# An attention and LoRA-MLP block: normalisation of the next rows on GpSimd, mixer stores and drain splits shared out anew

## The chip, the cores and the metric

One Trainium2 chip, one of its NeuronCores. The metric is the device time in microseconds (us), the median of several executions. The engines are called TensorE (PE in the profile, its weight loads PEld), VectorE (DVE), ScalarE (ACT), GpSimd (POOL) and SyncE (SP). SyncE only issues DMAs here.

## What is computed

A chain of three blocks in float32, for 16 sequences of 205 tokens (128 from a mixer, 77 of text) and width 1024:

```python
h = s4d_kernel(log_dt, C=x, B, inv_A_real, A_imag, 1024)   # (16, 128, 1024)
h = jnp.concatenate([h, txt], axis=1)                      # (16, 205, 1024)
h = h + attention(layernorm(h), Wqkv, Wo)   # 32 heads of 32, one shared k and v, ALiBi, causal
h = h + ffn(layernorm(h), base_W, base_b, router, A, B)    # base product + routed LoRA of 8 experts, rank 16
```

The layer norms have no weights: `(x - mean) / sqrt(var + 1e-5)`. A product in full float32 is made of three matmuls in a rounded format: each operand is split into a high part (ScalarE copies with rounding) and a low part (VectorE subtracts the high part from the original), and high x high, high x low and low x high are summed.

## The kernel before

It has three blocks, one after the other; at the end of a block all engines meet.

**The mixer** (`mixer_block`) makes the first 128 rows of every sequence in eight steps of 16 channels: VectorE and ScalarE make a table, TensorE multiplies, ScalarE copies PSUM to `Y` (L269), and the copy goes to DRAM (`h_dram`) in eight stores of 128 KB a step. SyncE issues all of them (L220), but in the last step only the first `SP_LAST` = 2; ScalarE issues the other six (L284). SyncE then waits until all stores have landed and loads the 128-row tiles of the first two sequences into `ht` (L224), which ends its part. VectorE meanwhile normalises their text rows (L405 to L417).

**Attention** (`attention_block`) works on eight pairs of sequences. A pair is one call of `body`, with nine slots of eight turns (72 turns); every engine walks through the same turns in its own program. In a slot TensorE does one of the nine products of the projections (`main_step`, L733; a turn is one of eight chunks of the contraction) and beside it, turn by turn, one head of a unit (a group of eight heads of one sequence): its scores (L702, L703), and for the unit before it the transposes of the probabilities (L711 to L713). Scores of a pair's units run from slot 5 to slot 3 of the next body; slot 4 has none. The work on a head goes around the engines: scores, then VectorE adds mask and takes the row minimum (`bias_head`, L926), ScalarE takes the exponential and its sum (L828), VectorE the reciprocal for four heads at a time (`recip`, L932, at turn 5 of a slot for the first half, and at turn 2 of the next slot for the second), GpSimd multiplies (L899: two instructions, "a product" below), TensorE transposes, VectorE copies to SBUF (`copy_turned`, L938), TensorE multiplies by the values (L724, L727). Scores and transposes have two PSUM banks each, so TensorE may be two heads ahead of VectorE. High and low parts of a projection are made in the slot behind it (L856, L966).

The rows of the next pair are loaded in slot 1 into the four tiles of `ht` (128, 77, 128, 77 rows of 1024). VectorE takes their statistics from turn 14 on (`ln_stats`, L983, L986), computes the reciprocal root in eleven chained steps (`ln_rstd`, turns 26 to 36) and applies the normalisation in place at turns 38, 39, 40 and 41 (`ln_apply`, L999, one tile each). Each apply raises `xn_ready`; TensorE waits for the fourth and turns the tiles, chunk by chunk, from slot 8 on (`turn_ln`, L748). Semaphore `chain` counts the linked steps, 23 a pair.

In the last pair and the drain behind it (a ninth `body` with no projections) the weights `Wo` and `B` are loaded in nine pieces and split in halves, in place of the projection weights, at the turns of `SPLIT_AT` on ScalarE (L873) and two turns later on VectorE (L1021); the last piece has turns 73 and 75, which are turns 1 and 3 of the drain. The drain also splits three tiles of the attention output (ScalarE L836; VectorE L942 in two halves, the first tile at drain turns 2 and 3) and multiplies them by `Wo` from drain turn 4 on (`out_step`, L795). The second half of that product needs all pieces split and comes at drain turn 12.

**The MLP** (`mlp_block`) goes over 26 tiles of 128 tokens. Its first two products are the attention output times `Wo` (`attn_out`, L1202, two PSUM banks); the second one waits until VectorE has added the first to the residual (L1314, L1315), and VectorE does that behind seven of the ten splits of the MLP weights (L1389), whose raw values come by DMA from `base_dram` (L1171). The attention tile is split whole: ScalarE L1271, VectorE L1328.

Of the kernel before, what the change touches and what calls it, by code (L numbers as in the profile page):

```python
# [27 lines left out]
KC = DM // 128  # L28
# [13 lines left out]
SLOTS = 9  # L42
BANKS = 3
GH = 8
# [57 lines left out]
RSQRT_LINKS = 1 + 3 * NEWTON  # L102
# [32 lines left out]
def mixer_block(nc, ctx, io, W):  # L135
# [48 lines left out]
    SP_LAST = 2  # L184
# [254 lines left out]
def attention_block(nc, ctx, io, W):  # L439
# [99 lines left out]
    SPLIT_AT = [GH * (n + 1) + 4 + 3 * h for n in range(WO_PIECES - 1) for h in range(2)] + [GH * SLOTS + 1, GH * SLOTS + 3]  # L539
# [52 lines left out]
    with nc.Block() as block:  # L592
# [293 lines left out]

        @block.gpsimd
        def _(pool):
            def body(p, first, last):
                for slot, main, sj, tj, aj in slots(p, first, last):  # L890
                    for unit, half in ((tj, 1), (sj, 0)):
                        if unit is None:
                            continue
                        q, j = unit
                        pool.wait_ge(recip_done, 16 * q + 2 * j + half + 1)
                        for t, (n, cols) in enumerate(((CH, slice(0, CH)), (TXT, slice(CH, CH + S)))):
                            w = P[0:n, j % 2, 4 * half:4 * half + 4, cols]
                            r = rden[0:n, j % 2, half, t, :].unsqueeze(2).to_broadcast((n, 4, cols.stop - cols.start))
                            lastp = nc.gpsimd.tensor_tensor(w, w, r, ALU.mult)  # L899
                        lastp.then_inc(probs_ready, 1)  # L900
# [14 lines left out]
        APPLY_AT, APPLY_EVERY = 38, 1  # L915
        CHAINS, TEXT_CHAINS = 8 + 4 + 1 + RSQRT_LINKS, 4 + 2

        @block.vector
        def _(dve):
# [82 lines left out]
            def body(p, first, last):  # L1002
                link = Chain(dve, chain, CHAINS * (p + 1) - TEXT_CHAINS if last is False else 0, const_ready)
                for slot, main, sj, tj, aj in slots(p, first, last):
                    for i in range(GH):
# [25 lines left out]
                        if last is False:  # L1031
# [6 lines left out]
                            for s in range(4):  # L1038
                                if turn == APPLY_AT + APPLY_EVERY * s:
                                    ln_apply(p + 1, s, link)  # L1040
# [24 lines left out]
def mlp_block(nc, ctx, io, W):  # L1065
# [57 lines left out]
    a_hi, a_lo, wo_done, wo_read = sem("a_hi"), sem("a_lo"), sem("wo_done"), sem("wo_read")  # L1123
    x_ready, biased = sem("x2_ready"), sem("h2_biased")
# [32 lines left out]
    with nc.Block() as block:  # L1157
# [38 lines left out]
        def _(pe):  # L1196
# [14 lines left out]
            def attn_out(t, par, n, between=None):  # L1211
                a = [w[:, par] for w in aT]
                pe.wait_ge(a_lo, t + 1)
                wait_count(pe, wo_read, t)
                three(wo_ps[0], n, a, wo, slice(0, 512), KC)
# [45 lines left out]
        def _(act):  # L1261
# [5 lines left out]

            def a_split(half_t, t, par, n):
# [14 lines left out]
            a_split(0, 0, 0, 128)  # L1283
# [23 lines left out]
        def _(dve):  # L1307
            v = nc.vector

            def residual_ln(t, par, half_t, n, link):  # L1310
# [13 lines left out]
                v.tensor_scalar(xn[0:n, :], x[0:n, :], mv[0:n, 0:1], rstd[0:n, 0:1], ALU.subtract, ALU.mult).then_inc(x_ready, 1)  # L1324

# [59 lines left out]
            att_lo(0, 0, 128)  # L1385
# [115 lines left out]
```

## Time and profile before

| | |
|---|---|
| median of 3 runs (lowest, highest) | 1586.72 us (1586.70, 1587.28) |
| the profiled execution | 1590.28 us, span 1588.5 us |
| busy share PE, DVE, ACT, POOL | 92%, 70%, 47%, 25% |
| mixer / attention / MLP, roughly | 0 to 154, 154 to 924, 924 to 1588 us |
| chain that ended last | PE 40% of the span, DMA 1%, VectorE, ScalarE and SyncE each 0% |
| longest wait of POOL L899 in all | 402.6 us, on the reciprocals of VectorE (L932) |

Busy time of a stage is compared between engines; a busy TensorE is near what it can do only where its waits are short. A timeline row gives start, duration, engine, line of the source and operation (out <- in), and in brackets how long the engine sat idle before it and what released it. The chain of work is followed back from the last instruction; here it reaches back only through the MLP to the start of that block, so attention has to be read from waits and timelines.

### The profile page before, as it was taken

To read this page: it belongs to the slowest core of one execution; us is meant where nothing else is said; L and a number is where in the kernel's file an instruction comes from. 1 tells how busy PE (TensorE), PEld (TensorE's weight loads), DVE (VectorE), ACT (ScalarE), POOL (GpSimd) and SP (SyncE) were. 2 spreads that over 40 slices of the span, in tenths; PEclk is the share of its full clock that TensorE was granted. 3 is DMA by queue.
4 is the path that set the end of the run, shared out by engine and by line. 5 is a ranking of instruction groups with operands and counts; after the bars stand their busy time and mean duration, and the time that the engine had idled before them with its cause. 6 is when DMAs were issued, how large, how long until landed. Compare 5 with 4: busy or idle time off the path is not lost. (4 is left out here: it accounts for less than half of the span.)

```text
span 1588.5 us, 28828 instructions
## 1 busy us (share of the span) xinstructions
PE 1454.7 (92%) x9700; PEld 1302.3 (82%) x9700; DVE 1119.1 (70%) x4187; ACT 743.7 (47%) x2642; POOL 402.1 (25%) x289
## 2 busy tenths in 40 slices
PE   0475899999999999999998979999999999999999
PEld 0475888888888788888887769999999999999888
DVE  8999689898988989898988755444444444444464
ACT  3595287887878687887887531111111111111101
POOL 0000154444445354444444400101010000000010
PEclk9988899999999999999999999999999999999999
DMA  9846555465636455465666251212121212121211
GB/s 293 280 99 139 99 81 114 65 128 85 121 59 120 85 81 116 66 129 80 132 149 120 88 198 40 80 40 79 40 79 40 79 40 79 40 79 40 70 49 41
DMA packets 107501, 152.51 MB, mean 96 GB/s; under 512 B 9060, under 2 KB 93412, under 8 KB 106456
## 3 DMA queue, kind: packets, MB, share of 16 engines
q1 hardware_dynamic: 105752, 150.27, 40.9%
q8 instruction: 60, 0.98, 0.3%
q10 hardware_dynamic: 1632, 0.79, 0.3%
q14 instruction: 57, 0.47, 0.1%
HBM read 73.90 MB, written 51.38 MB: 79 GB/s over the span
## 5 line engine op out<-in xcount | busy, mean ns | idle before, releaser
L828 ACT ACTIVATE P<-P,nmax 128x128 f32<-128x128 f32 (+1 forms) x1024 | 434.3, 426 | 95.2 <-DVE nmax L926 91.7
L899 POOL TENSOR_TENSOR P<-P,rden 128x512 f32<-128x512 f32 (+1 forms) x256 | 331.8, 1318 | 402.9 <-DVE rden L932 402.6
L926 DVE CUSTOM_DVE_ANT_0 P<-sc,mask 128x128 f32<-128x128 f32 (+1 forms) x1024 | 292.4, 323 | 71.3 <-PE sc L703 66.4
L733 PE MATMUL pr<-xT_hi,wq_hi 128*128 128x410 f32 x576 | 242.7, 421 | 0.7 <-DVE xT_lo L953 0.7
L938 DVE COPY PTR<-pt 128x282 f32<-128x282 f32 x512 | 221.1, 432 | 16.5 <-PE pt L713 15.4
L1202 PE MATMUL b<-w_hi,x2T_hi 128*128 128x390 f32 (+3 forms) x624 | 214.4, 344 | 1.0 <-DVE x2T_lo L1334 1.0
L1202 PE MATMUL b<-w_lo,x2T_hi 128*128 128x390 f32 (+3 forms) x624 | 212.5, 341 | 0.0
L1202 PE MATMUL b<-w_hi,x2T_lo 128*128 128x390 f32 (+3 forms) x624 | 212.0, 340 | 0.0
L1295 POOL TENSOR_TENSOR ht<-ht 128x1024 f32<-128x1024 f32 (+1 forms) x24 | 58.1, 2420 | 575.2 <-DVE ht L1324 575.2
L733 PE MATMUL pr<-xT_lo,wq_hi 128*128 128x410 f32 x576 | 201.3, 349 | 0.0
L733 PE MATMUL pr<-xT_hi,wq_lo 128*128 128x410 f32 x576 | 200.3, 348 | 0.0
L828 ACT ACTIVATION_READ_ACCUMULATOR P<-P,nmax 128x1 f32 (+1 forms) x1024 | 191.8, 187 | 0.0
L1266 ACT ACTIVATE x2T_hi<-x 128x512 fp32r<-128x512 f32 (+1 forms) x52 | 30.7, 591 | 294.4 <-PE x L1225 294.4
L711 PE MATMUL pt<-ident,P 128*128 128x128 f32 x512 | 144.5, 282 | 19.7 <-DVE PTR L938 18.9
L1202 PE MATMUL wo<-wq_hi,aT_hi 128*128 128x512 f32 (+1 forms) x368 | 147.5, 401 | 8.0 <-DVE aT_lo L1328 6.2
L1202 PE MATMUL wo<-wq_hi,aT_lo 128*128 128x512 f32 (+1 forms) x368 | 147.1, 400 | 0.0
L1202 PE MATMUL wo<-wq_lo,aT_hi 128*128 128x512 f32 (+1 forms) x368 | 145.9, 396 | 0.0
L703 PE MATMUL sc<-Ks,Qs 100*77 100x206 f32 x512 | 137.7, 269 | 0.0
L433 PE MATMUL mix_ps<-Q,X 128*128 128x128 f32 x512 | 70.3, 308 | 73.0 <-DVE Q L398 73.0
L433 PEld LDWEIGHTS mix_ps<-Q,X 128*128 128x128 f32 x512 | 69.2, 223 | 73.9 <-issue 73.9
L702 PE MATMUL sc<-Ks,Qs 100*128 100x128 f32 x512 | 125.8, 246 | 1.2 <-DVE nmax L926 1.1
L1202 PEld LDWEIGHTS b<-w_hi,x2T_hi 128*128 128x128 f32 (+1 forms) x624 | 116.5, 187 | 2.9 <-DVE x2T_lo L1334 1.2
(196 smaller groups left out, 2936.6 us busy)
## 6 DMA issues: line engine op xcount, KB each, us to landing
Qs<-q_hi SPq DMA_DIRECT2D x128, 205.0 KB, 4.8
ht<-h_dram SPq DMA_DIRECT2D x42, 512.0 KB, 3.6
Qs<-q_lo SPq DMA_DIRECT2D x64, 205.0 KB, 5.7
att_dram<-att SPq DMA_DIRECT2D x64, 205.0 KB, 2.9
at<-att_dram SPq DMA_DIRECT2D x25, 512.0 KB, 4.9
out<-ht SPq DMA_DIRECT2D x23, 512.0 KB, 2.6
h_dram<-Y SPq DMA_DIRECT2D x58, 128.0 KB, 3.1
h_dram<-in_txt SPq DMA_DIRECT2D x1, 4928.0 KB, 37.8
```

What stands on the lines that cost most here:

```text
L433: last = nc.tensor.matmul(out, x[:, step % 2, j].rearrange("p a c -> p (a c)"), Q[:, step % QRING, j, :], start=first, stop=not first)
L702: nc.tensor.matmul(bank[:, 0:CH], q[:, 0:CH], Ks[0:QR, g // 2, b, 0:CH], start=True, stop=True)
L703: nc.tensor.matmul(bank[0:TXT, CH:CH + S + 1], q[:, CH:S], Ks[0:QR, g // 2, b, :], start=True, stop=True).then_inc(scores_done, 1)
L711: nc.tensor.transpose(bank[:, 0:CH], src[:, 0:CH], ident[:])
L733: last = nc.tensor.matmul(out, w[a][:, i, cols], xT[x][:, i, :], start=(i == 0 and m == 0), stop=(i == KC - 1 and m == 2))
L828: last = nc.scalar.activation(P[rows, j % 2, i, cols], P[rows, j % 2, i, cols], ACT.Exp, scale=-1.0, bias=nmax[at], accum_out=den[at])
L899: lastp = nc.gpsimd.tensor_tensor(w, w, r, ALU.mult)
L926: lastv = v.tensor_tensor_reduce(P[0:n, j % 2, i, cols], sc[i % 2][0:n, cols], mask[0:n, m], 1.0, 3.0e38, ALU.add, ALU.min, nmax[0:n, j % ...
L938: v.tensor_copy(PTR[:, j % 2, i, :], pt[i % 2][:, 0:S + TXT]).then_inc(pT_copied, 1)
L1202: last = nc.tensor.matmul(bank[0:n, 0:cols.stop - cols.start], lhs[a][:, k, 0:n], w[b][:, k, cols], start=(start and k == 0 and m == 0), s ...
L1266: nc.scalar.activation(xT[0][:, 4 * half:4 * half + 4, 0:n], src, ACT.Copy).then_inc(xT_hi, 1)
L1295: nc.gpsimd.tensor_tensor(rows(t, par)[0:n, :], rows(t, par)[0:n, :], base_b[0:n, :], ALU.add).then_inc(biased, 1)
```

## The change

Four edits:

1. `ln_apply` of the next pair goes from VectorE (turns 38 to 41) to GpSimd, the same arithmetic on the same tiles in place. The four tiles stand at points of GpSimd's program given by `APPLY_AT`, as (slot, half): ahead of the place of the second-half product and of the first-half product of slot 5, and ahead of the first-half product of slots 6 and 7. Slot 5 has no second-half product. The first waits for the chain of VectorE.
2. The stores of the last mixer step are shared 5 (SyncE) to 3 (ScalarE).
3. The last two halves in `SPLIT_AT` go from turns 73 and 75 to 76 and 79.
4. The first attention tile of the MLP is split in two halves of four chunks, and TensorE's first product begins when the first half is there and waits for the second in its middle.

```diff
-    SP_LAST = 2
+    SP_LAST = 5
...
-    SPLIT_AT = [GH * (n + 1) + 4 + 3 * h for n in range(WO_PIECES - 1) for h in range(2)] + [GH * SLOTS + 1, GH * SLOTS + 3]
+    SPLIT_AT = [GH * (n + 1) + 4 + 3 * h for n in range(WO_PIECES - 1) for h in range(2)] + [GH * SLOTS + 4, GH * SLOTS + 7]
...
+        APPLY_AT = [(5, 1), (5, 0), (6, 0), (7, 0)]
+        CHAINS, TEXT_CHAINS = 8 + 4 + 1 + RSQRT_LINKS, 4 + 2
...
         @block.gpsimd
         def _(pool):
+            def apply_ln(p, s):
+                n = TILES[s][2]
+                if s == 0:
+                    pool.wait_ge(rows_ready, 3)
+                    pool.wait_ge(chain, CHAINS * (p + 1) - TEXT_CHAINS)
+                nc.gpsimd.tensor_scalar(ht[0:n, s, :], ht[0:n, s, :], mv[0:n, s, 0:1], rstd[0:n, s:s + 1],
+                                        ALU.subtract, ALU.mult).then_inc(xn_ready, 1)
+
             def body(p, first, last):
                 for slot, main, sj, tj, aj in slots(p, first, last):
                     for unit, half in ((tj, 1), (sj, 0)):
+                        if last is False and (slot, half) in APPLY_AT:
+                            apply_ln(p + 1, APPLY_AT.index((slot, half)))
                         if unit is None:
                             continue
...
-                            for s in range(4):
-                                if turn == APPLY_AT + APPLY_EVERY * s:
-                                    ln_apply(p + 1, s, link)
...
             def attn_out(t, par, n, between=None):
                 a = [w[:, par] for w in aT]
-                pe.wait_ge(a_lo, t + 1)
+                first = isinstance(t, int) and t == 0
+                if first:
+                    pe.wait_ge(first_lo, 1)
+                else:
+                    pe.wait_ge(a_lo, t + 1)
                 wait_count(pe, wo_read, t)
-                three(wo_ps[0], n, a, wo, slice(0, 512), KC)
+                three(wo_ps[0], n, a, wo, slice(0, 512), KC, between=(lambda: pe.wait_ge(a_lo, 1)) if first else None)
...
+            def a_first(half, done):
+                k = slice(half * KC // 2, (half + 1) * KC // 2)
+                nc.scalar.activation(aT[0][:, 0, k, :], at[:, 0, k, :], ACT.Copy).then_inc(done, 1)
...
-            a_split(0, 0, 0, 128)
+            act.wait_ge(a_loaded[0], 16)
+            a_first(0, first_hi)
+            a_first(1, a_hi)
...
+            def lo_first(half, ready, done):
+                k = slice(half * KC // 2, (half + 1) * KC // 2)
+                dve.wait_ge(ready, 1)
+                v.tensor_tensor(aT[1][:, 0, k, :], at[:, 0, k, :], aT[0][:, 0, k, :].bitcast(F32), ALU.subtract).then_inc(done, 1)
...
-            att_lo(0, 0, 128)
+            lo_first(0, first_hi, first_lo)
+            lo_first(1, a_hi, a_lo)
```

## Rows read from the trace of the kernel before

**Rows 1.** Busy time by stage: window, length, PE, PEld, DVE, ACT, POOL, clock, DMA, GB/s.
```profile
300.00:400.00 100.00, 96.47 (x788) 84.53 (x787) 87.66 (x428) 78.45 (x321) 46.02 (x36) 1.00 0.56 96
...
955.00:1500.00 545.00, 545.00 (x2858) 498.24 (x2858) 251.35 (x766) 58.95 (x126) 50.08 (x21) 1.00 0.17 58
```

**Rows 2.** Timeline, pair 1, slot 5: start, us, engine, line, operation, idle before.
```profile
282.19 0.22 PE L702 MATMUL sc<-Ks,Qs 100*128 100x128 f32 x1
...
283.08 0.80 DVE L999 TENSOR_SCALAR ht<-ht,mv,rstd 77x1024 f32<-77x1024 f32 x1
...
283.22 0.23 PE L702 MATMUL sc<-Ks,Qs 100*128 100x128 f32 x1
...
283.80 0.44 DVE L938 COPY PTR<-pt 128x282 f32<-128x282 f32 x1
...
284.30 0.33 PE L711 MATMUL pt<-ident,P 128*128 128x128 f32 x1 [0.74 <-DVE PTR L938]
...
285.21 0.23 PE L702 MATMUL sc<-Ks,Qs 100*128 100x128 f32 x1
```

**Rows 3.** Timeline of TensorE, slot 5 of the first pair.
```profile
196.73 0.33 PE L702 MATMUL sc<-Ks,Qs 100*128 100x128 f32 x1 [0.72 <-DVE nmax L926]
```

**Rows 4.** Timeline of GpSimd and of TensorE, pair 2, slots 6 to 8.
```profile
382.72 5.08 POOL L899 TENSOR_TENSOR P<-P,rden 128x512 f32<-128x512 f32 x4 [3.48 <-DVE rden L932]
...
390.15 2.56 POOL L899 TENSOR_TENSOR P<-P,rden 128x512 f32<-128x512 f32 x2 [2.35 <-DVE rden L932]
...
390.87 0.28 PE L711 MATMUL pt<-ident,P 128*128 128x128 f32 x1
...
397.09 0.53 PE L748 MATMUL pr<-ident,ht 128*128 128x128 f32 x4
```

**Rows 5.** Timeline of GpSimd, an operation with one tensor input.
```profile
163.61 0.87 POOL L906 CAST Ks<-crow 4x824 fp32r<-4x824 f32 x1 [8.44 <-DVE ht L999]
```

**Rows 6.** Costliest groups of the page: GpSimd's addition of 1,024 elements.
```profile
L1295 POOL TENSOR_TENSOR ht<-ht 128x1024 f32<-128x1024 f32 (+1 forms) x24 | 58.1, 2420 | 575.2 <-DVE ht L1324 575.2
```

**Rows 7.** Timeline of the end of the mixer, queues of SyncE and ScalarE.
```profile
138.69 6.12 SPq L220 DMA_DIRECT2D h_dram<-Y  x7
...
143.98 6.68 ACTq L284 DMA_DIRECT2D h_dram<-Y  x6
...
153.02 0.84 SPq L224 DMA_DIRECT2D ht<-h_dram  x2
```

**Rows 8.** Busy time by windows in the middle of those stores, columns as in rows 1.
```profile
146.00:148.00 2.00, 0.00 (x0) 0.00 (x0) 1.93 (x4) 0.00 (x0) 0.00 (x0) 1.00 0.87 132
```

**Rows 9.** Timeline of the drain, slot 0: VectorE, GpSimd and TensorE.
```profile
856.29 0.68 DVE L942 TENSOR_TENSOR xT_lo<-at,xT_hi 128x512 fp32r<-128x512 f32 x1
...
857.17 3.00 POOL L899 TENSOR_TENSOR P<-P,rden 128x512 f32<-128x512 f32 x2 [4.71 <-DVE rden L932]
...
857.83 0.93 DVE L1021 TENSOR_TENSOR wq_lo<-ht,wq_hi 128x512 fp32r<-128x512 f32 x1
...
858.68 2.04 DVE L942 TENSOR_TENSOR xT_lo<-at,xT_hi 128x512 fp32r<-128x512 f32 x1
...
860.77 0.80 PE L795 MATMUL pr<-wq_hi,xT_hi 128*128 128x512 f32 x1 [2.79 <-DVE xT_lo L942]
...
867.69 0.29 DVE L926 CUSTOM_DVE_ANT_0 P<-sc,mask 128x128 f32<-128x128 f32 x1 [1.84 <-PE sc L703]
```

**Rows 10.** Busy time by windows behind that wait, columns as in rows 1.
```profile
860.70:865.50 4.80, 4.72 (x17) 4.15 (x18) 3.46 (x19) 1.89 (x8) 1.35 (x2) 0.50 0.30 38
```

**Rows 11.** Timeline of the start of the MLP stage, ScalarE and TensorE.
```profile
924.11 2.00 ACT L1271 ACTIVATE aT_hi<-at 128x1024 fp32r<-128x1024 f32 x2 [6.97 <-PEq L592]
...
926.48 0.80 PE L1202 MATMUL wo<-wq_hi,aT_hi 128*128 128x512 f32 x1 [6.23 <-DVE aT_lo L1328]
...
941.49 0.48 PE L1202 MATMUL wo<-wq_hi,aT_hi 128*128 128x512 f32 x1 [1.80 <-DVE ht L1315]
```

**Rows 12.** The chain that ended last, at the same place: start, us, what.
```profile
938.79 0.96 DVE w_lo L1389
```

More of the change, by code:

```diff
@@ L914, in attention_block @@
         STATS_AT, RSTD_RATE = 14, 1
-        APPLY_AT, APPLY_EVERY = 38, 1
-        CHAINS, TEXT_CHAINS = 8 + 4 + 1 + RSQRT_LINKS, 4 + 2
         @block.vector
@@ L1123, in mlp_block @@
     a_hi, a_lo, wo_done, wo_read = sem("a_hi"), sem("a_lo"), sem("wo_done"), sem("wo_read")
+    first_hi, first_lo = sem("first_hi"), sem("first_lo")
     x_ready, biased = sem("x2_ready"), sem("h2_biased")
```

## The prediction, made before the changed kernel was run

> **What bounds the kernel now.** I first read busy time by stage. In a steady hundred microseconds of attention TensorE is busy 96.47 us and VectorE 87.66, and in the long MLP stage TensorE never pauses (545.00 of 545) [rows 1]. So TensorE sets the time in both, and the only thing to be won in attention is what TensorE loses waiting for an engine that is nearly full. Next I read the timeline at the place where the normalisation is applied. The reader is to see TensorE's head-by-head rhythm: score matmuls start at 282.19 and at 283.22, 1.03 us apart, and then only at 285.21, 1.99 us later. In between the transposes wait for VectorE's copy (L938, 283.80, ends 284.24), which stands in VectorE's queue behind an apply of 0.80 us (L999) [rows 2]. The stall is shown as 0.74, but the rhythm lost 1.99 - 1.03 = 0.96 us, and that is what I count. The same stall comes once in every later body with a next pair. The first body, which has no older pair's transposes, waits for a score bias instead, also just behind an apply: idle 0.72 [rows 3].
>
> **GpSimd applies (the main part).** Removed from VectorE: four instructions of 0.80 us in each of seven bodies. Two run in slot 4, which has no scores, and TensorE did not wait there. The other two sit in turns 40 and 41 beside bias, copy and q_lo. The copy that TensorE wanted at 283.56 (284.30 - 0.74) ended 0.68 us late. Both applies of slot 5 lie ahead of it, so it would end at least 0.80 us sooner and the wait is gone. What would be late next is the score matmul that VectorE itself waits for, which is TensorE's own pace. Gain: 7 x 0.96 = 6.7 us (I take the first body like the others). It can't be more than that by much; it can be down to 0 if some other wait takes the same place.
>
> Added to GpSimd: 28 instructions on 1,024 elements per partition with one tensor input. The trace shows no such one. Below stands the conversion of 824 elements, 0.87 us, so 1.06 ns an element and 1.1 us for 1,024 [rows 5]; above stands the addition of two 1,024-element tensors, 2.42 us [rows 6]. I take 1.1, the one-input row being the nearest in kind, and keep 2.42. s0 and s1 fall in GpSimd's long pause ahead of slot 5's product, and wait for the last link of the reciprocal root, which they follow as before. s2 goes between the two products of slot 6, which now run back to back from 382.72 to 387.80. The second of them is pushed to 388.9 (390.2 at 2.42), and TensorE turns its heads from 390.87. s3 comes behind the first product of slot 7, which starts at 390.15 and ends at 392.71, so it is done at 393.8 (395.1), and TensorE's first LN transposes start at 397.09 [rows 4]. So everything is hidden at either price. Without that cover an apply longer than 390.87 - 387.80 = 3.07 us would show once per body. The new chain wait stands at the head of GpSimd's queue with only slot 5's product behind it, and VectorE has finished that chain two turns earlier. Later stages have nothing of this.
>
> **Stores of the last mixer step.** ScalarE issues 3 of the 8 instead of 6, SyncE 5 instead of 2. ScalarE's six issues take 6.68 us from 143.98, so 1.11 each; SyncE's seven before took 6.12, so 0.87 each. SyncE then waits for all of them and issues the two loads of rows at 153.02 [rows 7]. Everything up to TensorE's first transposes hangs on those loads, so what the stores gain is gained whole. If issuing were the limit, five at 0.87 end at 148.3 instead of 150.66: 2.3 us won. But the DMA engines are 0.87 busy in the middle of it [rows 8], and the bytes stay the same. 13% free over the 9.0 us from 143.98 to 153.02 is 1.2 us, and I take a third, 0.4. The lower end is one store's place behind SyncE's older stores, -0.87. ScalarE has nothing else to do there.
>
> **Drain splits.** The two halves of the last Wo piece move from drain turns 1 and 3 to 4 and 7 on ScalarE, and two turns behind on VectorE. Now VectorE does that piece's first subtraction at 857.83 (0.93) and only then the second half of the attention rows' low part, at 858.68, taking 2.04 where the first half took 0.68. TensorE waits for it 2.79 us and starts the output product at 860.77 [rows 9]. With the Wo half gone, the attention half stands at 857.83. GpSimd's product runs beside it from 857.17 to 860.17, and the 2.04 ends just after that. The instruction that stood there, of the same shape, took 0.93, so I take 857.83 + 0.93 = 858.76 against 860.72: 1.96 us won. Ends: 0.0, if it waits until 860.17 and then takes 0.68 (860.85), and 2.2, if it takes 0.68 at once.
>
> The Trainium skill (SBUF — State Buffer, Who interferes with whom) says that a VectorE instruction with two SBUF inputs contends with a GpSimd instruction that reads SBUF, whichever comes second waiting until the first is done. By that rule the 2.04 is waiting, and the trace agrees: it ends 0.55 us behind the product. By that rule the moved half would also wait behind the product of turn 77 and take about 2.0 instead of 0.7, and the sum would be up to 0.2 us smaller.
>
> The moved halves: one lands at turn 78, where VectorE now idles 1.84 us before the next bias (867.69) [rows 9]. The other at turn 81 adds 0.68 to a full stretch and can cost up to 0.7. I take 0 for both. TensorE's clock is at 0.50, the 1.2 GHz level, from 860.70 to 865.50 after the waits; these 4.8 us cost 2.4 [rows 10]. If the fall stays away that is won too, +2.4. If the half clock begins and ends at the same moments, TensorE now spends 6.7 us in it, 3.4 lost instead of 2.4, so -1.0. I take 0, the fall as it is.
>
> **First piece of the MLP split in halves.** ScalarE's two copies take 2.00 us together, the low part follows, and TensorE starts at 926.48 [rows 11]. With half the copy and half the subtraction ahead of it TensorE starts some 1.0 us earlier. But its second product waits on nothing of that: it starts at 941.49, 1.80 idle, released by the residual, which VectorE does behind the weight split ending at 939.75, itself fed by a DMA [rows 11, 12]. TensorE is then merely idle 2.8 us instead of 1.8. Two extra small fixed costs on ScalarE and VectorE are hidden by the weight loads. Gain 0.
>
> **Sum.** 6.7 + 0.4 + 1.96 + 0 + 0 = 9.1 us. The profiled execution took 1590.28 us (span 1588.5), 3.56 above the median of the runs shown, 1586.72; the difference is carried over to the median: 1577.7.
>
> **The rivals.** (a) The half clock returns at the MLP's start. The idle of 2.8 us is as long as the 2.79 us in the drain, behind which TensorE stood at 0.50; the 1.80 of now did no harm [rows 9, 11]. For it: the equal length. Against: it is one fall behind one such wait, and nothing says that it always follows. At the drain's price, 2.4 us: 1580.1. Chance 0.18. (b) The attention stall goes only partly, because ScalarE's exponentials or the PSUM buffers hold TensorE at nearly the same turn. For it: VectorE is at 88%. Against: the copy is late by 0.68 us and the applies ahead of it are longer than that. Half of 6.7 back: 1581.1. Chance 0.12. (c) VectorE's saved time lies on no path and the stall stays; that is the change moving work and nothing else. Left are 0.4 + 1.96: 1584.4, within the bound of no change. Against it stands the copy directly behind the apply [rows 2]. Chance 0.05. (d) Slower: GpSimd's apply is long. Its place is s2 in slot 6, from 3.07 us on, and then s3, which must end by 397.09, 4.38 us after 392.71. Above some 4.4 us a body loses more than it and its share of the rest wins (3.07 + 9.1/7). At 5.7 us it would be 7 x (5.7 - 3.07) = 18 us lost: 1596. Both prices in the trace are well below, so 0.03.
>
> **How the numbers follow.** The forecast as summed has 0.62, with its bounds of clock and stores in it. About 0.2%, 3.2 us, can be told from no change. Forecast, (a) and (b) are faster: 0.92, less 0.02 for bad ends meeting. (c) and that make the same 0.07; (d) slower 0.03. The range goes down to the drain's fall staying away and 1 us more from the stores (1577.7 - 3.4 = 1574.3) and up to (b) with the stores' loss (1581.1 + 0.9 = 1582.0); (c) and (d) and both tails are left out.
>
> **What would show it.** Right: the transposes of turn 43 with no wait for the copy, and pairs about 0.96 us shorter; GpSimd's applies near 1.1 us; TensorE's first output product in the drain released 2 us earlier against its neighbours; the loads of rows issued a little before 153.0; an idle of about 2.8 us ahead of the MLP's second product with an unchanged start of it against the stage's start. Wrong: a wait of TensorE on GpSimd's product or on the applied rows, an apply above 3 us, a granted clock of 0.5 behind the MLP's first product, or a stall of TensorE of the same size at a neighbouring turn.

## The result, and the profile after

The changed kernel takes 1585.57 us (median of 20 runs, 1583.29 to 1587.97). The kernel before, 20 runs beside them, takes 1588.53 (1586.64 to 1590.89). The ratio is 0.9981 (95% interval 0.9975 to 0.9986), so some 3.0 us were won where 9.1 were forecast, and 1585.57 lies above the range. One part of the distance is the base: the three runs shown for the kernel before had a median of 1586.72, among the lowest of its values and 1.8 below the median of the 20. The sum set against the 20 runs would have said 1579.4. The other part, 6.1 us, is a step that failed.

The profiled execution of the changed kernel took 1585.24 us (span 1583.4). I read its views in the order of the prediction. First, busy time by windows, columns as in [rows 1]:

```profile
300.00:400.00 100.00, 96.59 (x788) 84.34 (x787) 84.88 (x420) 77.50 (x315) 65.43 (x43) 1.00 0.54 93
```

VectorE came down from 87.66 and GpSimd went up from 46.02 to 65.43. TensorE, which sets the time, has only 0.12 us more work done in the same hundred. So the work moved, and the time hardly did. The edits shift line numbers: in what follows L912 is the L899 of the kernel before (GpSimd's product), L897 the new apply on GpSimd, L943 the reciprocal (L932) and L949 the copy (L938). Next, the groups by line in attention (busy us, mean ns of one):

```profile
L912 POOL TENSOR_TENSOR P<-P,rden 128x512 f32<-128x512 f32 (+1 forms) x256 | 331.8, 1318 | 268.7 <-DVE rden L943 268.3
...
L897 POOL TENSOR_SCALAR ht<-ht,mv,rstd 128x1024 f32<-128x1024 f32 (+1 forms) x28 | 105.8, 3782 | 26.0 <-DVE rstd L113 26.0
```

An apply on GpSimd takes 3.78 us. I had taken 1.1 [rows 5] with 2.42 as the upper end [rows 6]. Then TensorE's waits (us in all, times, longest):

```profile
PE pt L711 <- DVE PTR L949: 14.1, 34, 1.2
...
PE pt L711 <- POOL P L912: 4.3, 7, 0.7
```

The transposes waited 18.9 us in 40 places for VectorE's copy before, and wait 14.1 in 34 now. But there is a new row: they wait 7 times, once per body with a next pair, for GpSimd's product. The timelines show both. At the old place (pair 1, slot 5, [rows 2]) TensorE's score matmuls now keep their rhythm of 1.03 us:

```profile
279.53 0.22 PE L702 MATMUL sc<-Ks,Qs 100*128 100x128 f32 x1
...
280.55 0.22 PE L702 MATMUL sc<-Ks,Qs 100*128 100x128 f32 x1
...
281.59 0.23 PE L702 MATMUL sc<-Ks,Qs 100*128 100x128 f32 x1
```

At the new one, GpSimd in pair 2, slots 6 and 7, as in [rows 4]:

```profile
380.00 2.56 POOL L912 TENSOR_TENSOR P<-P,rden 128x512 f32<-128x512 f32 x2 [3.53 <-DVE rden L943]
382.55 3.78 POOL L897 TENSOR_SCALAR ht<-ht,mv,rstd 128x1024 f32<-128x1024 f32 x1
386.29 5.08 POOL L912 TENSOR_TENSOR P<-P,rden 128x512 f32<-128x512 f32 x4
391.36 3.78 POOL L897 TENSOR_SCALAR ht<-ht,mv,rstd 77x1024 f32<-77x1024 f32 x1
```

and TensorE at the same place:

```profile
386.96 0.22 PE L702 MATMUL sc<-Ks,Qs 100*128 100x128 f32 x1
...
387.98 0.23 PE L702 MATMUL sc<-Ks,Qs 100*128 100x128 f32 x1
...
388.91 0.33 PE L711 MATMUL pt<-ident,P 128*128 128x128 f32 x1 [0.60 <-POOL P L912]
...
389.82 0.23 PE L702 MATMUL sc<-Ks,Qs 100*128 100x128 f32 x1
```

The two products of slot 6 ran back to back before. Now the third apply stands between them, the second product starts 6.29 us after the first (380.00 to 386.29) where it had been some 2.5 [rows 4], and TensorE, which wants that half's probabilities for its transposes, idles 0.60. As in [rows 2] the idle time is the smaller part of it: the score matmuls are 389.82 - 387.98 = 1.84 us apart instead of 1.02, so 0.82 is lost. What the first stall had cost is given back about two slots later. The fourth apply ends at 395.14 (391.36 + 3.78), just when TensorE wants the rows: its weight loads for the transposes of `turn_ln` waited 7 times for an apply, 1.2 us in all, its matmuls never.

The drain, as in [rows 9]:

```profile
854.79 3.00 POOL L912 TENSOR_TENSOR P<-P,rden 128x512 f32<-128x512 f32 x2 [4.71 <-DVE rden L943]
...
855.45 0.93 DVE L953 TENSOR_TENSOR xT_lo<-at,xT_hi 128x512 fp32r<-128x512 f32 x1
...
856.44 0.79 PE L795 MATMUL pr<-wq_hi,xT_hi 128*128 128x512 f32 x1 [0.55 <-DVE xT_lo L953]
...
859.20 2.56 POOL L912 TENSOR_TENSOR P<-P,rden 128x512 f32<-128x512 f32 x2 [1.41 <-DVE rden L943]
...
861.07 1.24 DVE L1032 TENSOR_TENSOR wq_lo<-ht,wq_hi 128x512 fp32r<-128x512 f32 x1
```

The second half of the attention tile's low part takes the 0.93 us of the forecast instead of 2.04, and TensorE idles 0.55 instead of 2.79. The moved half takes 1.24 and TensorE does not wait for it. The granted clock (windows, columns as in [rows 1]), first ahead of the output product in the kernel before:

```profile
854.00:858.00 4.00, 2.08 (x13) 1.31 (x12) 3.96 (x17) 4.00 (x14) 0.83 (x1) 1.00 1.08 150
858.00:860.70 2.70, 0.00 (x0) 0.00 (x0) 2.70 (x3) 1.63 (x7) 2.17 (x2) 0.62 1.13 177
```

and in the changed kernel:

```profile
853.00:856.40 3.40, 1.84 (x8) 1.26 (x8) 3.40 (x15) 3.21 (x13) 1.61 (x2) 0.64 1.08 180
856.40:859.00 2.60, 2.56 (x9) 2.27 (x10) 1.78 (x11) 1.57 (x7) 1.40 (x1) 0.50 1.10 143
859.00:861.00 2.00, 2.00 (x9) 1.71 (x9) 0.88 (x6) 0.94 (x4) 1.80 (x2) 0.56 0.34 44
861.00:863.00 2.00, 2.00 (x22) 0.92 (x22) 1.68 (x4) 1.10 (x5) 0.76 (x1) 1.00 0.00 0
```

The half clock (0.50, the 1.2 GHz level) still comes. But it does not begin behind the wait for the output product, as I had read it in [rows 10]. Before, it began inside that wait: a mean of 0.62 over 858.00 to 860.70 is a fall at about 858.65. In the changed kernel it began at about 854.0 (0.64 over 853.00 to 856.40), 2.5 us ahead of the output product and behind an idle stretch of TensorE from about 852.4 to 853.56. It lasts until about 860.8: 4.3 us behind the first output product, against 4.7 before. Last, the start of the MLP, as in [rows 11]:

```profile
919.60 1.15 ACT L1283 ACTIVATE aT_hi<-at 128x512 fp32r<-128x512 f32 x2 [6.98 <-PEq L592]
...
921.01 0.80 PE L1211 MATMUL wo<-wq_hi,aT_hi 128*128 128x512 f32 x1 [5.28 <-DVE aT_lo L1348]
...
936.45 0.48 PE L1211 MATMUL wo<-wq_hi,aT_hi 128*128 128x512 f32 x1 [1.91 <-DVE ht L1334]
```

TensorE starts 0.96 us sooner against the stage (1.41 us behind ScalarE's first copy instead of 2.37), and the second product still waits for the residual.

**The account by stages.** The table takes its marks from the timelines: TensorE's first transposes of attention (L748), its transposes of v in the first and in the last pair (L754, one slot of every body; behind the last of them no next pair is normalised), its first output product of the drain (L795), and ScalarE's first copy of the MLP. Its last row is the time at half clock behind the output product, by windows of 0.5 us. Columns are called by the first letters of the experiments' labels, below.

| us | before | after | e3 | f1 | f2 | f3 | f4 | e1 | e2 | g1 | g2 |
|---|---|---|---|---|---|---|---|---|---|---|---|
| start to first transposes | 163.59 | 162.18 | 161.55 | 161.72 | 161.72 | 163.25 | 162.00 | 161.40 | 162.03 | 161.12 | 161.94 |
| from there to v of the last pair | 660.08 | 659.12 | 659.83 | 659.79 | 661.39 | 659.49 | 654.43 | 654.16 | 653.33 | 654.66 | 652.92 |
| of that, from v of the first pair on | 623.61 | 623.71 | 623.35 | 623.33 | 623.35 | 623.36 | 619.08 | 619.05 | 617.94 | 617.83 | 617.53 |
| from v of the last pair to the output product | 37.10 | 35.14 | 35.13 | 37.11 | 35.11 | 37.07 | 35.11 | 35.11 | 35.09 | 35.11 | 35.15 |
| from there to the MLP's first copy | 63.34 | 63.16 | 63.00 | 63.59 | 64.11 | 62.76 | 63.47 | 63.40 | 62.88 | 63.89 | 62.75 |
| half clock in that piece | 4.7 | 4.3 | 3.9 | 5.2 | 6.4 | 3.4 | 5.0 | 4.8 | 3.7 | 6.0 | 3.4 |

In the changed kernel attention is 0.96 us shorter, the piece of the drain 1.96, the start 1.41 and all that follows 0.77 (727.73 to 726.96). That is 5.1 for this pair of executions. They stand 1.75 above and 0.33 below their medians, which takes it to the measured 3.0. The first row differs by more than two microseconds between executions in which nothing of it was changed, the second by up to 1.9 (f2 to f3). The third row shows that this scatter lies in the first pair: from its turn of v on, the kernel before, e3, f1, f2 and f3 agree within 0.3, and the changed kernel has won nothing there (623.71). The fourth row agrees within 0.1 among kernels with the same splits. The fifth follows the sixth: each microsecond of half clock costs 0.44 us (a line through the eleven columns misses none by more than 0.04), and when the half clock begins differs from execution to execution: in f1, whose drain is that of the kernel before, it began 5.0 us ahead of the output product, in the kernel before 2.1.

### The profile page after: what moved, and what is told of

The parts are those of the page before. It is cut to its first block and busy times, and to the rows that moved or that the text cites. A ratio compares the mean times of both kernels' runs of the same rounds, so it can differ in the third digit from the quotient of the medians.

```text
span 1583.4 us, 28837 instructions
## 1 busy us (share of the span) xinstructions
PE 1456.7 (92%) x9700; PEld 1303.6 (82%) x9700; DVE 1100.1 (69%) x4160; ACT 744.4 (47%) x2643; POOL 507.3 (32%) x317
## 5 line engine op out<-in xcount | busy, mean ns | idle before, releaser
L912 POOL TENSOR_TENSOR P<-P,rden 128x512 f32<-128x512 f32 (+1 forms) x256 | 331.8, 1318 | 268.7 <-DVE rden L943 268.3
L949 DVE COPY PTR<-pt 128x282 f32<-128x282 f32 x512 | 221.2, 432 | 27.4 <-PE pt L713 26.4
L711 PE MATMUL pt<-ident,P 128*128 128x128 f32 x512 | 144.6, 282 | 19.4 <-DVE PTR L949 14.1
```

Of the source, the lines that this page charges most:

```text
L711: nc.tensor.transpose(bank[:, 0:CH], src[:, 0:CH], ident[:])
L949: v.tensor_copy(PTR[:, j % 2, i, :], pt[i % 2][:, 0:S + TXT]).then_inc(pT_copied, 1)
```

## The experiments

**Where do the applies belong?** Theory A: GpSimd's apply is 3.78 us long by itself, and only the place between the two products of slot 6 costs anything. Rival B: VectorE's and GpSimd's shares collide wherever an apply stands. The first run moves the third and the fourth apply ahead of both products of their slots:

```diff
-        APPLY_AT = [(5, 1), (5, 0), (6, 0), (7, 0)]
+        APPLY_AT = [(5, 1), (5, 0), (6, 1), (7, 1)]
```

> The changed kernel with the third and fourth apply each one product earlier on GpSimd, at (6, 1) and (7, 1). Theory A (the gain in attention is lost because an apply of 3.78 us stands between the two back-to-back products of slot 6, and the second of these is then late for TensorE): GpSimd has a pause of 3.53 us ahead of the first product of slot 6, so the waits of TensorE on GpSimd's product (4.3 us in all) fall to under 0.5 us, the distance from pair to pair falls from 89.42 to about 88.6 us, and the kernel is 5 to 6 us faster than the changed one, a ratio to before of about 0.9945. Theory B (VectorE and GpSimd hold each other up wherever they run side by side, and the place does not matter): no change, ratio 0.998.

Measured: 1582.12 us (1580.16 to 1582.97) against 1588.29, ratio 0.9960 (0.9947 to 0.9974). GpSimd at the same place of pair 2:

```profile
372.54 2.56 POOL L912 TENSOR_TENSOR P<-P,rden 128x512 f32<-128x512 f32 x2 [2.14 <-DVE rden L943]
375.09 3.79 POOL L897 TENSOR_SCALAR ht<-ht,mv,rstd 128x1024 f32<-128x1024 f32 x1
378.84 5.09 POOL L912 TENSOR_TENSOR P<-P,rden 128x512 f32<-128x512 f32 x4
```

and TensorE's waits:

```profile
PE pt L711 <- DVE PTR L949: 14.4, 34, 1.2
...
PE pt L711 <- POOL P L912: 1.3, 1, 1.3
```

The apply now fills the 3.5 us that GpSimd idled ahead of the slot's products, is as long as before, and the products are only pushed by the quarter microsecond by which it overruns. Attention is 5.9 us shorter than before in the table (e1). Five pairs from the second's turn of v to the seventh's take 88.54 us each, against 89.40 in the changed kernel. So A holds, as to the place. In the total the version won some 3.3 us on the changed kernel by the two ratios, less than the 5 to 6 expected. The wait of 1.3 us that is left stands at 205.57, in the first body, where GpSimd begins its first apply only at 189.12, after 21.2 us of waiting for VectorE, and then works without a pause until 216.9.

The second run takes only two of the four away from VectorE, the last two, and puts them into slot 5, GpSimd's longest pause:

```diff
-        APPLY_AT = [(5, 1), (5, 0), (6, 0), (7, 0)]
+        APPLY_AT = [None, None, (5, 1), (5, 0)]
...
-                if s == 0:
+                if s == 2:
...
+                            for s in range(2):
+                                if turn == 38 + s:
+                                    ln_apply(p + 1, s, link)
```

> The changed kernel with the first two tiles applied by VectorE in slot 4, as before, and only the last two by GpSimd, in its long pause ahead of slot 5's product. Theory A: of the four applies on VectorE only the two in slot 5 cost TensorE anything, so this has the whole gain and no wait on GpSimd: no wait at turn 43, no wait on the product, pairs of about 88.6 us, ratio about 0.9945, the same as the kernel with the applies moved forward. Theory C (each VectorE apply costs TensorE, wherever it stands): about half of that gain.

Measured: 1579.94 us (1579.12 to 1582.02) against 1588.29, ratio 0.9948 (0.9935 to 0.9962), 8.3 us faster than before. This is the lowest median of the versions that compute everything, and I call it the best version below, although the ratio of f4 further down is the same. GpSimd's program in pair 2:

```profile
362.64 7.55 POOL L897 TENSOR_SCALAR ht<-ht,mv,rstd 128x1024 f32<-128x1024 f32 x2 [0.75 <-DVE rstd L113]
372.34 2.56 POOL L912 TENSOR_TENSOR P<-P,rden 128x512 f32<-128x512 f32 x2 [2.14 <-DVE rden L943]
378.42 5.08 POOL L912 TENSOR_TENSOR P<-P,rden 128x512 f32<-128x512 f32 x4 [3.53 <-DVE rden L943]
385.85 2.56 POOL L912 TENSOR_TENSOR P<-P,rden 128x512 f32<-128x512 f32 x2 [2.35 <-DVE rden L943]
```

The two long instructions end at 370.2, 2.1 us before the next product, and the products of slot 6 run back to back as in [rows 4]. TensorE waits for a product once, 0.2 us. The first two applies never stalled TensorE on VectorE, since slot 4 has no scores; the two that did are the two that were moved. Attention is 660.08 - 653.33 = 6.75 us shorter, near the forecast's 6.7 and got with half of the moved work. Of this, 5.67 us stand behind the first pair's turn of v, where the table hardly scatters; the rest is in the stretch that does, so that the agreement to 0.1 is in part luck (g1, with the same applies, won 5.4).

The third puts all four back on VectorE and keeps the other edits:

```diff
-        APPLY_AT = [(5, 1), (5, 0), (6, 0), (7, 0)]
+        APPLY_AT = []
...
+                            for s in range(4):
+                                if turn == 38 + s:
+                                    ln_apply(p + 1, s, link)
```

> The changed kernel with all four applies back on VectorE at turns 38 to 41; stores, drain and first MLP piece as changed. Theory A: the applies on GpSimd gain only 0.1 us a pair as they stand, about 1 us in all and 1 in the first pair less 1 in the last, so this is 0 to 2 us slower than the changed kernel and the rest of the change carries 2 to 3 us, ratio 0.998 to 0.999, pairs of 89.55 us. Theory B: the applies carry the gain of 3 us and the rest nothing, ratio 1.000.

Measured: 1586.52 us (1585.87 to 1587.25), ratio 0.9986 (0.9977 to 0.9995), or 2.2 us won where the changed kernel won 3.0. Attention is 659.83, within 0.3 of the kernel before. So of the 3.0 us that the whole change brought, about 2 come from the small edits. What is left for the large one, some 0.8 us, is not clear of noise: the two intervals overlap, and behind the first pair's turn of v this version is even 0.36 us shorter than the changed kernel. This run also had the long idle ahead of the MLP's second product that rival (a) asks for, 2.73 us, the first window below, with the clock at 1.00 in it and behind it:

```profile
934.30:937.00 2.70, 0.06 (x1) 0.00 (x0) 2.56 (x5) 2.30 (x4) 0.00 (x0) 1.00 1.06 398
937.00:941.00 4.00, 3.91 (x17) 3.21 (x18) 3.51 (x15) 0.06 (x1) 0.00 (x0) 1.00 0.58 164
```

Finally the third apply alone, to see whether the fourth had a part in it:

```diff
-        APPLY_AT = [(5, 1), (5, 0), (6, 0), (7, 0)]
+        APPLY_AT = [(5, 1), (5, 0), (6, 1), (7, 0)]
```

> The changed kernel with only the third apply moved one product earlier, to (6, 1); the fourth stays at (7, 0). If the third alone is what made TensorE wait (a product pushed from 387.80 by 3.78 us against a need at 390.87, as rival (d) of the prediction priced it), this has the gain of the kernel with both moved: waits on GpSimd under 2 us in all, ratio about 0.996. If the fourth matters as well (it ends 3.78 us behind the first product of slot 7, against 4.38 us of room), TensorE waits at its first transposes of rows in slot 8 and the ratio stays at 0.997 to 0.998.

Measured: 1581.56 us (1579.70 to 1582.43), ratio 0.9948 (0.9935 to 0.9962), the wait on GpSimd's product once, 1.3 us, as in the first run. The third apply alone decides; the fourth, between the first product of slot 7 and the second, costs nothing at 3.78 us (pairs of 88.53 us, as in the other two versions), as the bound of 4.38 in the prediction has it.

**Why 3.78 us?** A set of GpSimd instructions on a tile of its own at the start of the mixer, each waiting for the one before, twice over; the rest is the changed kernel:

```diff
+            for rep in range(2):
+                x = probe[:, 0:1024]
+                step(g.tensor_copy(x, x))
+                step(g.tensor_scalar(x, x, 1.0, None, ALU.mult))
+                step(g.tensor_scalar(x, x, 1.0, 1.0, ALU.subtract, ALU.mult))
+                step(g.tensor_scalar(x, x, c[:, 0:1], None, ALU.subtract))
+                step(g.tensor_scalar(x, x, c[:, 0:1], c[:, 1:2], ALU.subtract, ALU.mult))
...
+                step(g.tensor_tensor(x, x, x, ALU.mult))
+                step(g.tensor_tensor(x, x, c[:, 0:1].to_broadcast((128, 1024)), ALU.mult))
```

> The changed kernel with eighteen extra instructions of GpSimd on a tile of their own at the start of the mixer, where GpSimd is idle: copy, multiply by a constant, subtract and multiply by constants, subtract a per-partition value, subtract and multiply by per-partition values (128 rows, 77 rows, 512 elements), and products of two tensors and of a tensor with a broadcast column. If the price of 3.78 us comes from the per-partition values, the forms with constants take 1.0 to 1.3 us and the forms with values over 2; if it comes from the two operations, the one-operation forms take about half of 3.8; if VectorE's work beside it in attention lengthens it, the same form takes clearly less than 3.78 here. The time of the kernel itself should not move by more than 1 us.

The timeline of GpSimd (start, us), mostly the second round:

```profile
31.00 1.04 POOL L298 COPY probe<-probe 128x1024 f32<-128x1024 f32 x1
32.13 2.84 POOL L299 TENSOR_SCALAR probe<-probe 128x1024 f32<-128x1024 f32 x1
35.05 3.64 POOL L300 TENSOR_SCALAR probe<-probe 128x1024 f32<-128x1024 f32 x1
38.80 2.94 POOL L301 TENSOR_SCALAR probe<-probe 128x1024 f32<-128x1024 f32 x1
41.84 4.22 POOL L302 TENSOR_SCALAR probe<-probe 128x1024 f32<-128x1024 f32 x1
46.17 6.67 POOL L303 TENSOR_SCALAR probe<-probe 77x1024 f32<-77x1024 f32 x1
...
59.92 2.50 POOL L305 TENSOR_TENSOR probe<-probe 128x1024 f32<-128x1024 f32 x1
62.50 2.22 POOL L306 TENSOR_TENSOR probe<-probe 128x1024 f32<-128x1024 f32 x1
```

A copy of 1,024 elements takes 1.04 us, near the 1.1 of my extrapolation from [rows 5]. But one arithmetic operation on the same elements takes 2.8, more than the half of 3.8 that I had expected, and two take 3.64; values of each partition in place of constants add 0.1 to 0.6. So it is the kind of work, not the count of inputs, that sets the price: the apply costs more than the addition of two tensors. Why the engine needs that long, these runs do not show. The shorter forms of the probe (77 rows at 4.43 and 6.67, 512 elements at 3.90 and 6.90) are longer than or near the full one in spite of their smaller tiles; I take them to be stretched by VectorE's work beside them, which is not shown, and read no price by length from them; in attention the 77-row apply takes the 3.78 of the 128-row one. The expectation on the total missed: the kernel took 1602.66 us in its one run (span 1600.9), some 17 more, and 15.3 of them lie ahead of TensorE's first transposes (177.48 against 162.18). VectorE's instructions of the mixer stretched beside the probe, for instance

```profile
27.00 1.98 DVE L352 TENSOR_TENSOR X<-small 128x128 f32<-128x128 f32 x1
28.91 0.28 DVE L353 TENSOR_TENSOR X<-par 128x128 f32<-128x128 f32 x1
```

two of one form, 1.98 and 0.28 us. The probe was not light, and its own longer durations carry that too.

The other test of the same point runs the changed kernel with a copy in place of each apply, so the normalisation of the rows of pairs 1 to 7 is left out and only the price of GpSimd's instruction changes:

```diff
-                nc.gpsimd.tensor_scalar(ht[0:n, s, :], ht[0:n, s, :], mv[0:n, s, 0:1], rstd[0:n, s:s + 1],
-                                        ALU.subtract, ALU.mult).then_inc(xn_ready, 1)
+                nc.gpsimd.tensor_copy(ht[0:n, s, :], ht[0:n, s, :]).then_inc(xn_ready, 1)
```

> The changed kernel with each of GpSimd's 28 applies replaced by a plain copy of the tile onto itself, so the normalisation of the rows of pairs 1 to 7 is left out; places, waits and counts are the same. The copy took 1.04 us by itself, near the 1.1 us that the prediction took for the apply. If the price of the apply was the step that failed, the rest of the prediction holds here: no wait of TensorE on GpSimd, pairs of about 88.6 us, ratio 0.994 to 0.9955. If the place in GpSimd's program or the waits themselves cost, TensorE still waits for the product in slot 7 and the ratio stays near 0.998.

Measured: 1579.58 us (1578.43 to 1580.34) against 1588.6, ratio 0.9941 (0.9928 to 0.9955), or 9.4 us by the ratio and 9.0 between the medians. Among the groups by line stands

```profile
L897 POOL COPY ht<-ht 128x1024 f32<-128x1024 f32 (+1 forms) x28 | 28.6, 1038 | 25.7 <-DVE rstd L113 25.7
```

and no wait of TensorE on a product. With a price near the one I had assumed, the same program wins what I had forecast. Its pairs take 88.54 us, as long as those of the versions with applies of 3.78 us in better places. So GpSimd's longer work costs nothing by itself; only the place does.

**The small edits alone, in the kernel before.** The stores:

```diff
-    SP_LAST = 2
+    SP_LAST = 5
```

> The kernel before with only the stores of the last mixer step shared 5 to 3. My sum gave this 0.4 us, with bounds -0.9 and 2.3. In the trace of the changed kernel the loads of rows went out 8.57 us behind the first store of the last step on ScalarE, before 9.04 us. Theory A (the DMA engines set the end, and the two queues fill them a little better): 8.4 to 8.8 us here, and a ratio of 0.9997, not to be told from 1. Theory B (issuing set it): under 7.5 us and a ratio of 0.9985.

Measured: 1588.73 us (1586.74 to 1590.23) against 1589.10, ratio 0.9997 (0.9988 to 1.0006): no difference in the total. The loads of rows are issued 8.09 us behind ScalarE's first store, where they stood 9.04 behind it before [rows 7]:

```profile
143.15 3.04 ACTq L284 DMA_DIRECT2D h_dram<-Y  x3
151.24 0.84 SPq L224 DMA_DIRECT2D ht<-h_dram  x2
```

That is 0.95 sooner than in the kernel before, between the two expectations and nearer to A. But it is not the edit that shows here: the other executions with `SP_LAST` = 2 have 8.14 (f2), 8.29 (f3) and 7.72 (g1), and all seven with 5 lie between 7.09 and 8.71. The means are 8.30 and 8.19. The seven profiled executions with this edit (table) reach the first transposes after 161.83 us in the mean (161.40 to 162.18), the four without after 162.42 (161.12 to 163.59). 0.6 us is smaller than that scatter.

The drain:

```diff
-    SPLIT_AT = [GH * (n + 1) + 4 + 3 * h for n in range(WO_PIECES - 1) for h in range(2)] + [GH * SLOTS + 1, GH * SLOTS + 3]
+    SPLIT_AT = [GH * (n + 1) + 4 + 3 * h for n in range(WO_PIECES - 1) for h in range(2)] + [GH * SLOTS + 4, GH * SLOTS + 7]
```

> The kernel before with only the last two halves of the Wo splits moved. Theory A (the low part of the attention rows stood behind the Wo half and then behind GpSimd's product): the wait of TensorE for its first output product falls from 2.79 to about 0.6 us, the stage from that wait to the MLP gets 2 us shorter, ratio 0.9988. Theory B (the wait returns at the second half of the output product, whose weights are now split later): the wait falls, but a new one of 0.5 to 2 us stands in front of a later output product, ratio 1.000.

Measured: 1586.74 us (1585.72 to 1589.32), ratio 0.9986 (0.9977 to 0.9995), 2.2 us faster. TensorE's wait ahead of the first output product:

```profile
858.22 0.80 PE L795 MATMUL pr<-wq_hi,xT_hi 128*128 128x512 f32 x1 [0.82 <-DVE xT_lo L942]
```

From v of the last pair it comes 35.11 us on, 1.99 sooner than before, and no wait is new. Behind it this execution lost 0.77 us again (64.11 against 63.34), as 6.4 us of the half clock lay behind the output product and not 4.7. So from v of the last pair to the MLP it won 1.2 us, not the 2 that I had expected.

The MLP's first piece, the same code as in the changed kernel:

```diff
-            a_split(0, 0, 0, 128)
+            act.wait_ge(a_loaded[0], 16)
+            a_first(0, first_hi)
+            a_first(1, a_hi)
...
-            att_lo(0, 0, 128)
+            lo_first(0, first_hi, first_lo)
+            lo_first(1, a_hi, a_lo)
```

> The kernel before with only the first attention tile of the MLP split in halves. Theory A (the second product waits for the residual behind the weight splits, whose data come by DMA): TensorE starts 1.1 us earlier in the stage, its idle ahead of the second product grows from 1.8 to about 2.8 us, the second product starts at the same distance from the stage's start, ratio 1.000. Rival (a) of the prediction: the clock falls to 0.5 behind that idle and the ratio is 1.001 to 1.0015. Theory C (the stage is set by TensorE's start): ratio 0.9993.

Measured: 1588.94 us (1586.37 to 1590.20), ratio 0.9999 (0.9990 to 1.0008). TensorE starts 1.41 us behind the stage instead of 2.37 and idles 2.40 instead of 1.80 ahead of the second product, with the clock at 1.00 behind it:

```profile
939.60:942.00 2.40, 2.32 (x10) 1.94 (x11) 2.19 (x7) 0.07 (x1) 0.00 (x0) 1.00 1.10 333
```

**Are stores and first piece worth keeping?** The best version with those two edits undone, the drain's kept:

```diff
-    SP_LAST = 5
+    SP_LAST = 2
...
-            act.wait_ge(a_loaded[0], 16)
-            a_first(0, first_hi)
-            a_first(1, a_hi)
+            a_split(0, 0, 0, 128)
```

> The kernel before with two parts alone: two of the four applies on GpSimd in its pause ahead of slot 5's product (the other two on VectorE in slot 4), and the later drain splits; stores and first MLP piece as before. If those two edits carry nothing, this is as fast as the kernel that has them as well, ratio 0.994 to 0.9955. If together they carry what each alone was too small to show, it is 1 us or more slower than that, ratio 0.9955 to 0.997.

Measured: 1582.10 us (1579.34 to 1582.95) against 1588.60, ratio 0.9956 (0.9942 to 0.9969). The interval overlaps with that of the version with all edits (0.9935 to 0.9962), and the value lies on the border between the two expectations. Inconclusive: the two edits together are worth something between nothing and about 2 us.

## Why the prediction was wrong, step by step

**The price of GpSimd's apply is the step that failed.** "I take 1.1, the one-input row being the nearest in kind, and keep 2.42." The instruction took 3.78 us, above both. The row that I called nearest in kind was a conversion, a form of copy, and a copy of this length does take 1.04. The apply is arithmetic, two operations an element, and of that the trace had only two-tensor rows. I also had no ground to take the addition as an upper bound: nothing excluded that two operations on one tensor cost more than one on two.

**What was built around that price held.** The prediction names the place (the third apply, between the products of slot 6), the length at which it decides (3.07 us), and the second limit (the fourth apply, from 4.38 us). 3.78 lies between the two: the third shows and the fourth does not, as the run with the third alone moved confirms. The mechanism of rival (d) came true, with its chance of 0.03 far too small, but not its sign, which it claimed from some 4.4 us on. By its formula 7 x (3.78 - 3.07) = 5.0 us would go back and 4.1 be left; in the rhythm each wait cost 0.82, the table has 659.12 - 653.33 = 5.8 between this and the best version, and 3.0 were left.

**The stall on VectorE's copy** went as forecast: from the second pair's turn of v to the seventh's a pair takes 89.53 us before and 88.53 in the best version, 1.00 less against the 0.96 of the prediction, and attention as a whole lost 6.75 us against the 6.7 of the sum. Rivals (b) and (c) fell with it, by the best version and by the run with copies. "Everything is hidden at either price": at 1.04 us nothing showed, in the run with copies; 2.42 lies below the 3.07 and was not run; neither was the right price.

**The drain**: 1.96 forecast, 1.96 in the changed kernel and 1.99 alone, with the 0.93 that I took for the half. The rule of the Trainium skill (SBUF — State Buffer, Who interferes with whom) that I weighed there says that of a VectorE instruction with two SBUF inputs and a GpSimd instruction that reads SBUF the one issued second waits until the first is done. The trace agrees, instruction by instruction, and more closely than I had seen. A product is two instructions on GpSimd, the first of 1.04 us. In the kernel before the first ended at 857.17 + 1.04 = 858.21, and the 0.93 ended at 858.76, 0.55 behind it; the second ended at 860.17, and the 2.04 at 860.72, again 0.55 behind. The changed kernel has the same 0.55 twice: the attention half ends at 856.38, the first instruction at 855.83, and the moved half at 862.31, the second instruction at 861.76. GpSimd's second instruction, with a VectorE instruction across its start, took 2.00 us where its mean is 1.59. So the 0.93 was right because the attention half came to stand 0.66 us behind the start of the product, just where the Wo half had stood, and not because of its shape. The moved half took 1.24 and not about 2.0, as it began later in its product, and TensorE did not wait for it.

**The half clock in the drain**: 0 forecast. I had put it down to the wait of 2.79 us and had it begin behind that; it began inside the wait, and in the changed kernel 2.5 us ahead of the output product. The half clock behind that product was 3.4 to 5.2 us long in the three executions with the early splits and 3.4 to 6.4 in the eight with the late ones, with means of 4.5 and 4.7. So 0 was near in the mean, by luck, and a single execution can lie 0.8 us off, as that of f2 does.

**The stores**: 0.4 forecast. At the loads' issue no effect can be told from the scatter of 7.7 to 9.0 us without the edit (means of 8.30 and 8.19), and the total moved by 0.5 (-1.0 to 1.9). So the 0.4 is neither shown nor refuted, and the bounds of -0.87 to 2.3 hold. In the changed kernel VectorE's normalisation of the text rows ends at 153.3, behind the loads' issue at 151.94, and only 0.5 before the next block begins, so much more could hardly be gained there.

**The first piece**: 0 forecast, 0.1 (-1.3 to 1.6) measured. Rival (a) fell: idles of 2.40 and 2.73 us at that place were followed by a full clock. Its ground was the misreading above: I had tied the half clock of the drain to the one wait of 2.79, but it began before that wait was over, and in the changed kernel it came without it. What makes it fall when it does, these runs leave open.

**The base** was 1.8 us too low, since three runs stood for the kernel, and the profiled execution, 3.56 above them, was carried back to their median. With the right price the forecast would still have been low by that.

## What to carry to other kernels

Price a moved instruction by a row of its own form (engine, operation, number of operations), not by its count of inputs or elements; where the trace has none, the nearest row is no upper bound, and a measured probe comes before the decision. Work out the length at which the new place begins to cost, as here 3.07 us, and when the price is unsure, give the chance of passing it by how unsure the price is. Move only the instructions that stalled someone, into the receiving engine's longest pause: two of four applies in slot 5 won all of the 6.75 us, and the other two only filled GpSimd. And compare an edit with several executions of what it leaves alone: the 0.95 us of the stores and the clock's part of the drain were of the size of that scatter.

## What the runs showed of the hardware

GpSimd takes 2.8 us for one arithmetic operation with a scalar on 128 x 1,024 elements in float32, 3.64 for two with constants and 3.78 for the form used here, against 1.04 for a copy and 2.42 for the sum of two tensors. Its 77-row apply costs the same 3.78 as the 128-row one. VectorE does the same apply in 0.80, so GpSimd is nearly five times slower at it. GpSimd and VectorE held each other up: VectorE's subtraction of two SBUF tiles (128 x 512, 0.68 us by itself) took 0.93, 1.24 and 2.04 us beside GpSimd's products and ended each time 0.55 us behind an instruction of GpSimd, and 18 extra GpSimd instructions in the mixer, where GpSimd was idle before, made the kernel some 17 us longer in one run. In the drain TensorE's clock fell to 0.50 at a moment that differs from execution to execution of the same code (2.1 us ahead of the output product in the kernel before, 5.0 in f1), and each microsecond of it cost 0.44 us of TensorE's time there.
